# Output stage: the variances of the layer norm are computed on POOL instead of VectorE

**Profile.** How to read it: one execution, slowest core, us unless ns; L and a number is a source line. 1 busy time by engine, 2 the same in 40 slices (tenths; PEclk the granted TensorE clock), 3 DMA queues, 4 the chain that set the end, 5 groups by cost and what they waited for, 6 DMA issues and landing times.

```text
span 1653.9 us, 26969 instructions
## 1 busy us (share of the span) xinstructions
PE 1322.3 (80%) x7117; PEld 1009.6 (61%) x7117; DVE 1358.5 (82%) x5739; ACT 933.8 (56%) x2450; POOL 1139.2 (69%) x1199
## 2 busy tenths in 40 slices
PE   4777877868888487286499999999999848988893
PEld 3555555545666375275377777777777637777672
DVE  6676867686866897796389999999999967999995
ACT  1666666664544365264135555556557624888885
POOL 6776766767777777777755777777777749566630
PEclk9888887789988655555799999999999958999997
DMA  4666668887765498265234444444444456888862
GB/s 135 201 217 217 196 211 248 263 266 225 224 204 171 146 330 278 89 205 171 81 96 129 143 144 144 144 144 141 138 150 136 149 181 247 304 296 292 288 227 90
DMA packets 234441, 316.92 MB, mean 192 GB/s; under 512 B 27002, under 2 KB 156870, under 8 KB 234288
## 3 DMA queue, kind: packets, MB, share of 16 engines
q1 hardware_dynamic: 188312, 207.29, 39.9%
q0 software_dynamic: 31488, 56.69, 11.6%
q10 hardware_dynamic: 14488, 51.22, 7.8%
HBM read 168.82 MB, written 154.13 MB: 195 GB/s over the span
## 4 chain that ended last, share of the span: by engine, by line
DVE 32%; PE 30%; DMA 9%; POOL 9%; issue 9%; ACT 8%; SPq 1%; ACTq 1%; DVEq 0%; POOLq 0%
PE ps_p_g L1464 13%; POOL gathered_f L686 7%; PE ps_x_g L1468 5%; DMA gathered_f<-in_x,gather_idx 3%; ACT xin_f L908 3%; DVE even_g L1725 3%; DMA xd_kept<-gathered_f 3%; PE ps_u_o L2032 3%; DVE odd_g L1725 3%; PE ps_qkv_f L809 2%; DVE rows L1196 2%; DMA x_table<-xin_f 2%; ACT rows L2064 2%; DVE rows L2149 2%; DVE st_f L263 2%
## 5 line engine op out<-in xcount | busy, mean ns | idle before, releaser
L686 POOL DMA_INDIRECT gathered_f<-in_x,gather_idx x392 | 373.1, 952 | 155.1 <-issue 110.9
L1464 PE MATMUL ps_p_g<-bases_sb_g,gathered_t_g 128*128 128x384 f32 (+1 forms) x1176 | 376.5, 455 | 2.7 <-DVE odd_g L1725 0.9
L1464 PEld LDWEIGHTS ps_p_g<-bases_sb_g,gathered_t_g 128*128 128x128 f32 x1176 | 206.6, 190 | 113.1 <-DVE odd_g L1725 13.3
L1357 POOL DMA_INDIRECT delta_table<-rows,scatter_idx x197 | 207.4, 1053 | 63.2 <-issue 56.6
L1384 POOL DMA_INDIRECT gathered_g<-x_table,gather_idx x196 | 191.7, 978 | 83.5 <-issue 57.3
L695 POOL DMA_INDIRECT x_table<-rows,scatter_idx x197 | 201.7, 1024 | 65.7 <-issue 62.5
L1725 DVE SCALAR_TENSOR_TENSOR even_g<-ps_p_g,coef,even_g 128x128 f32<-128x128 f32 x588 | 205.5, 349 | 50.5 <-ACT odd_g L1550 49.7
L2177 POOL TENSOR_TENSOR rows<-rows,a_all_o 128x256 f32<-128x256 f32 x196 | 160.9, 854 | 110.1 <-DMA rows<-delta_table 91.7
L1725 DVE SCALAR_TENSOR_TENSOR odd_g<-ps_p_g,coef,odd_g 128x128 f32<-128x128 f32 x588 | 203.8, 347 | 0.0
L1549 ACT ACTIVATE even_g<-ps_p_g,coef 128x128 f32<-128x128 f32 x196 | 71.9, 367 | 167.9 <-PE ps_p_g L1464 139.3
L2064 ACT ACTIVATE rows<-rows,shift_o,rstd_o 128x128 f32<-128x128 f32 x392 | 160.3, 483 | 2.0 <-ACT rows L2064 1.4
(11 more groups left out here) (363 smaller groups left out, 2918.2 us busy)
## 6 DMA issues: line engine op xcount, KB each, us to landing
sums_table<-rows SPq DMA_DIRECT2D x98, 256.0 KB, 4.6
xin_f<-in_x SPq DMA_DIRECT2D x48, 512.0 KB, 4.2
x_table<-xin_f ACTq DMA_DIRECT2D x48, 512.0 KB, 4.5
delta_table<-rows SPq DMA_DIRECT2D x48, 512.0 KB
xg_g<-x_table SPq DMA_DIRECT2D x48, 512.0 KB, 4.5
rows<-x_table SPq DMA_DIRECT2D x48, 512.0 KB, 5.5
rows<-delta_table SPq DMA_DIRECT2D x48, 512.0 KB, 6.7
out<-rows ACTq DMA_DIRECT2D x48, 512.0 KB, 6.0
```

Source lines behind the costliest of these rows:

```text
L686: nc.gpsimd.indirect_dma_start(out=ends[:, s, e, j, :], out_offset=None, in_=m["x"][:, :], in_offset=bass.IndirectOffsetOnAxis(ap=gather_i ...
L1357: nc.gpsimd.indirect_dma_start(out=m["delta_table"][:, :], out_offset=bass.IndirectOffsetOnAxis(ap=scatter_idx[:, col:col + 1], axis=0), i ...
L1464: mm(ps_p[:, j % 2, k, 0:b - a], ends_t[:, i % 2, j * P:(j + 1) * P], bases_sb[:, a:b], start=True, stop=True).then_inc(based[k][j % 2], 1)
```

**Old kernel.**

| | before |
|---|---|
| median of 3 runs | 1650.44 us (1649.79 to 1656.58) |
| the profiled execution | 1655.61 us, span 1653.9 us |
| busy share of the span | PE 80%, PEld 61%, DVE 82%, ACT 56%, POOL 69% |
| 1480 to 1520 us (output stage), busy of 40 us | PE 35.32, DVE 39.53, ACT 33.21, POOL 25.98 |
| the same stretch, clock and DMA | granted clock 1.00, DMA share 0.87, 298 GB/s |

**Computes.**

```python
def _layernorm(x, axis=-1, eps=1e-05):
    m = jnp.mean(x, axis=axis, keepdims=True)
    v = jnp.var(x, axis=axis, keepdims=True)
    return (x - m) / jnp.sqrt(v + eps)

x = _layernorm(x + _L0_gnn_ref(...), axis=-1)
# in _L1_gnn_ref, ft is the aggregated messages times norm, then
#   ft = ft + w_bias + x @ w_loop
#   mu = jnp.mean(ft, axis=0); var = jnp.mean((ft - mu) ** 2, axis=0)
#   ft = bn_gamma * (ft - mu) / jnp.sqrt(var + EPS) + bn_beta
#   return jax.nn.relu(ft)
x = _layernorm(x + _L1_gnn_ref(...), axis=-1)
```

**Patch.** POOL waits for the turn's statistics, makes sums and differences of the even and odd parts and the variance out of them in six instructions (the last four chained by semaphores), and then scales the delta rows of the turn three ahead. The mean sums now lie in SBUF (`means`) where they lay in PSUM. VectorE keeps `bn_stats`, the reciprocal and the shift. Before, POOL scaled as soon as delta had landed, up to eight turns ahead.

```diff
-    def sums():
-        return nc.vector.tensor_reduce(part[:, 0:2, :].rearrange("p k n -> p n k"), halves[:, :, 1:3, :], AX.X, ALU.add)
-
-    def differences():
-        stt(diff, st[:, :, 4], -2.0, part[:, 0, :], ALU.mult, ALU.add)
-        return stt(part[:, 2, :], st[:, :, 4], -2.0, part[:, 0, :], ALU.mult, ALU.add)
-
-    def square():
-        return stt(diff, diff, D / 4.0, part[:, 2, :], ALU.mult, ALU.mult)
-
-    def finish():
-        return tt(var, diff, part[:, 1, :], ALU.add)
...
-                    stt(shift[:, q4, :], mv[:, q4, 0, :], -0.5, rstd[:, q4, :], ALU.mult, ALU.mult)\
+                    stt(shift[:, q4, :], means[:, q4, :], -0.5, rstd[:, q4, :], ALU.mult, ALU.mult)\
                         .then_inc(scale_ready[q4], 1)
...
+            def variances(t):
+                s4, u4 = t.slot(4), t.uses(4)
+                link = LoopChain(pool, s_stat, STATS, t.g)
+                sums = st[:, s4, :, :]
+                pool.wait_ge(s_measured, t.g + 1)
+                if u4 > 0:
+                    pool.wait_ge(scale_ready[s4], u4)
+                nc.gpsimd.tensor_tensor(means[:, s4, :], sums[:, :, 1], sums[:, :, 4], ALU.add)
+                nc.gpsimd.tensor_tensor(spread[:, s4, :], sums[:, :, 2], sums[:, :, 5], ALU.add)
+                link(nc.gpsimd.tensor_tensor(diff[:, s4, :], sums[:, :, 1], sums[:, :, 4], ALU.subtract))
+                link(nc.gpsimd.tensor_tensor(scaled[:, s4, :], diff[:, s4, :], quarter[:, :], ALU.mult))
+                link(nc.gpsimd.tensor_tensor(square[:, s4, :], scaled[:, s4, :], diff[:, s4, :], ALU.mult))
+                nc.gpsimd.tensor_tensor(var[:, s4, :], square[:, s4, :], spread[:, s4, :], ALU.add)\
+                    .then_inc(zed[s4], 1)
...
             pool.wait_ge(s_ready, 1)
-            each_turn(scale)
+            for g in range(AHEAD):
+                scale(turn_at(g))
+            for g in range(NG):
+                variances(turn_at(g))
+                if g + AHEAD < NG:
+                    scale(turn_at(g + AHEAD))
```

More of the change, by code:

```diff
@@ L1909, in _ @@
                 .then_inc(s_var, 1)
[L1912 to L1920, removed]
-    def sums():
-        return nc.vector.tensor_reduce(part[:, 0:2, :].rearrange("p k n -> p n k"), halves[:, :, 1:3, :], AX.X, ALU.add)
-    def differences():
-        stt(diff, st[:, :, 4], -2.0, part[:, 0, :], ALU.mult, ALU.add)
-        return stt(part[:, 2, :], st[:, :, 4], -2.0, part[:, 0, :], ALU.mult, ALU.add)
-    def square():
-        return stt(diff, diff, D / 4.0, part[:, 2, :], ALU.mult, ALU.mult)
-    def finish():
-        return tt(var, diff, part[:, 1, :], ALU.add)
-    return rows, sums, differences, square, finish
 def output(nc, m):
@@ L1967, in output @@
         diff = sb("diff", [P, 4, CH])
+        means = sb("means", [P, 4, CH])
+        spread = sb("spread", [P, 4, CH])
+        scaled = sb("scaled", [P, 4, CH])
+        square = sb("square", [P, 4, CH])
+        quarter = sb("quarter", [P, CH])
         var = sb("var", [P, 4, CH])
@@ L1974, in output @@
         ps_a = ps("ps_a", [P, 512])
-        ps_m = ps("ps_m", [P, 512])
-        mv = ps_m[:, 0:4 * CH * 3].rearrange("p (s k j) -> p s k j", s=4, k=3)
         turned, turned_sb, lin = (sems(n) for n in ("turned", "turned_sb", "lin"))
@@ L1980, in output @@
             sems(n, 4) for n in ("zed", "sd_ready", "scale_ready", "normed", "x_out"))
-        s_add, s_relu, s_stat, s_rstd, s_rows, s_sqrt, s_sqrt_done, s_a, s_bc, s_ready, s_tail = (
-            sems(n, 1)[0] for n in ("add", "relu", "stat", "rstd", "rows", "sqrt", "sqrt_done", "a", "bc", "ready", "tail"))
+        s_add, s_relu, s_stat, s_rstd, s_rows, s_sqrt, s_sqrt_done, s_a, s_bc, s_ready, s_tail, s_measured, s_quarter = (
+            sems(n, 1)[0] for n in ("add", "relu", "stat", "rstd", "rows", "sqrt", "sqrt_done", "a", "bc", "ready", "tail", "measured", "quarter"))
         sent1, s_stats1 = m["layer1_sems"]
         block = m["block"]
-        STATS = 4
+        STATS, AHEAD = 3, 3
         @block.sync
@@ L2107, in _, with measure @@
             tt(w_scaled[:, :], m["wloop_sb"][:, :], a_all[:, :], ALU.mult).then_inc(s_ready, 1)
[L2109 to L2112, removed]
+            def measure(t, a, b):
+                for j in range(a, b):
+                    last = nc.vector.bn_stats(st[:, t.slot(4), j, :], z[:, t.slot(4), j, :])
+                return last
             def step(t, p):
                 halves = [slice(h * G, (h + 1) * G) for h in range(2)]
[L2117 to L2122, removed]
                 if t:
@@ L2129, in step @@
                     dve.wait_ge(d_scaled[s8], u8 + 1)
[L2130 to L2140, removed]
+                    for h in range(2):
+                        add(tt(z[:, s4, halves[h], :], ps_u[:, s, halves[h], :], delta[:, s8, halves[h], :], ALU.add),
+                            wait=False)
                     add.wait(1)
@@ L2143, in step @@
                         .then_inc(s_relu, 1)
[L2144 to L2147, removed]
                     add.wait(2)
@@ L2150, in step @@
                         .then_inc(x_used[s8], 1)
+                    dve.wait_ge(s_relu, t.g + 1)
+                    measure(t, 0, G)
+                    dve.wait_ge(x_used[s8], u8 + 1)
+                    measure(t, G, CH).then_inc(s_measured, 1)
                 if p:
[L2152 to L2161, removed]
+                    q4 = p.slot(4)
                     dve.wait_ge(sd_ready[q4], p.uses(4) + 1)
@@ L2179, in scale, with turn_at @@
                 last.then_inc(d_scaled[s8], 1)
+            def variances(t):
[12 more added lines that the diff above has]
+                    .then_inc(zed[s4], 1)
+            def turn_at(g):
+                return Turn(g // UNROLL, g % UNROLL)
             pool.wait_ge(m["renewed"], 1)
+            nc.gpsimd.memset(quarter[:, :], D / 4.0).then_inc(s_quarter, 1)
+            pool.wait_ge(s_quarter, 1)
             pool.wait_ge(s_ready, 1)
-            each_turn(scale)
+            for g in range(AHEAD):
[4 more added lines that the diff above has]
+                    scale(turn_at(g + AHEAD))
 def kernel(**inputs):
```

**Forecast.** The prediction took VectorE's turn in the output stage as the bound: 4.74 - 0.37 + 0.7 = 5.07 us, 0.19 us shorter, over 48 intervals 9 us, so 1641 us, range 1629 to 1655.

**After the run.** Run time went down by 1.3%.

| | before | after |
|---|---|---|
| median | 1651.15 us (4 runs, 1649.79 to 1656.58) | 1645.49 us (4 runs, 1626.08 to 1662.12) |
| the profiled execution | 1655.61 us, span 1653.9 us | 1638.1 us, span 1636.3 us |
| ratio after / before | | 0.9866, 95% interval 0.9829 to 0.9904 |
| first to last turn of the output stage, 48 intervals | 255.03 us, 5.31 us each | 230.38 us, 4.80 us each |

The four times after are 1626.08, 1638.10, 1652.88 and 1662.12 us, and the ratio counts only the first two, since executions more than 1.5% above the fastest are left out of it; the medians of all four have a ratio of 0.9966. Whether the other two are chance or a property of the kernel is a question for the experiments.

The account below looks back on a forecast made before the run.

Parts of the forecast that it names:

- VectorE sets the pace at 5.26 us, 4.74 of it its own work: Output stage: VectorE has no idle time in a 5.26 us turn; 0.52 us of it is relus stretched while POOL scales.
- The five instructions are worth 0.37 us of VectorE's stream: Output stage: five short instructions removed from VectorE overlap their neighbours, so they take about 0.37 us a turn.
- POOL will scale right after the variances, over both relus, at a cost of 0.7 us: Output stage: the change fixes when POOL scales, stretching both relus by 0.7 us a turn instead of 0.52.
- The predicted turn of 5.07 us: Output stage: VectorE's turn after the change, 4.74 - 0.37 + 0.7 = 5.07 us, 0.19 us shorter.
- The predicted 1641 us: Whole kernel: time after the change, from 9 us gained over 48 intervals of the output stage.
- ScalarE would need 4.83 us alone, and its wait for the variances goes: Output stage: ScalarE loses its 0.43 us wait a turn, since POOL can begin the variances right behind the statistics.
- The shift stays as it is: Output stage, VectorE: the prediction has no term for any change in the shift, so no size.
- The six POOL instructions take 1.3 us: Output stage: six tiny POOL instructions, 0.10 us each, with three chained waits between them, estimated at 1.3 us a turn.
- The slower case: Output stage: POOL sets the pace at 5.5 us a turn, about 1662 us; chance 0.13 of slower by over 0.5%.

**Why the prediction was right in time and wrong in mechanism.**

The main cause first. A turn of the output stage (5.26 us) was VectorE's own 4.74 us plus 0.52 us by which its two relu instructions were stretched while POOL scaled. The change takes 0.45 us of VectorE's own work away, and, in about half of the executions, it also sets POOL's scaling behind the relus, so that they need 0.69 us each instead of 0.88 and 1.02. Then ScalarE, at 4.81 us, sets the pace, and the kernel takes 1624.7 to 1638.1 us. In the other half the times are 1651.1 to 1662.1 us, the time of before: a trace with the same instructions and one more wait on POOL, which did not act, had the scaling on top of both relus, 1.25 and 1.21 us, and 5.39 us a turn. No trace of the changed kernel itself in its upper group was taken; that it is this order is inferred from that trace, from the distance (that trace's output stage is 26.2 us longer than the changed kernel's, 292.5 against 266.2 us, and the groups are 25.6 us apart), and from the kernel with a wait that keeps scalings off the relus, whose four times were all 1626.8 to 1632.3 us.

The sum closes to 0.05 us in every trace, as VectorE's turn without scaling plus the stretch of each relu over 0.68 and 0.69 us, and what else is read from the rows:

| kernel | alone | relus stretched by | other | sum | measured turn |
|---|---|---|---|---|---|
| before | 4.74 | 0.20 + 0.33 | | 5.27 | 5.26 |
| changed | 4.29 | 0.00 + 0.00 | shift 0.29, wait for TensorE 0.18 | 4.76 | 4.81 |
| scaling on top of the relus | 4.29 | 0.57 + 0.52 | | 5.38 | 5.39 |
| VectorE's work put back | 4.74 | 0.26 + 0.45 | | 5.45 | 5.46 |
| variances left out, early scaling | 4.29 | 0.09 + 0.36 | shift 0.10 | 4.84 | 4.89 |
| changed, scaling kept behind the relus | 4.29 | 0.00 + 0.00 | shift 0.34, wait for TensorE 0.12 | 4.75 | 4.80 |
| before, scaling moved behind the relus | 4.74 | 0.00 + 0.00 | wait for TensorE 0.23 | 4.97 | 4.95 |

("Measured turn" of before is 200 us over 38 turns in mid-stage.)

Point by point:

- *VectorE sets the pace at 5.26 us, 4.74 of it its own work.* Right. It is 4.74 us again with the short instructions put back, and 4.29 us with them gone.
- *The five instructions are worth 0.37 us of VectorE's stream.* Right for the instructions themselves, 0.37 us by the steps of a late turn. But 4.74 - 4.29 = 0.45 us went: another 0.07 us lies between the shift and the next addition, 0.18 us with the five on VectorE (in the kernel before, and with them put back) and 0.11 us without. The rows do not name its cause. With them gone, no variances computed and POOL scaling as before, the kernel took 1637.7 us against 1653.7.
- *POOL will scale right after the variances, over both relus, at a cost of 0.7 us.* This is the step that failed, twice. In the traced executions the cost is 0, since POOL runs late and its scaling lies beside `bn_stats`; in the other order it is 1.09 us. The predicted turn of 5.07 us was the steady turn of no trace. The predicted 1641 us lies between the groups, where no execution fell in 14; that the median of a few executions comes near it (1645.5 and 1644.1 us) is luck, since it mixes two orders of which neither takes that time.
- *ScalarE would need 4.83 us alone, and its wait for the variances goes.* Right in the number: 4.81 us in the changed kernel, with and without the wait that keeps scalings off the relus, its wait for the variances gone, and ScalarE's normalising of the rows alone now holds 64.5% of the stage's chain of waits. The reason given, that POOL begins the variances right behind the statistics, does not hold in the traced order: it begins them 1.2 us later, and they are still in time. ScalarE's turn was priced but not used in the sum, where it became the lower bound.
- *The shift stays as it is* (the prediction has no term for it). Missed: beside a scaling it takes 0.46 us instead of 0.17 since the means lie in SBUF. It cost nothing only because ScalarE set the pace: 4.29 + 0.29 = 4.58 us is below 4.81.
- *The six POOL instructions take 1.3 us.* Right where nothing is in their way: 1.34 us from the start of the first to the start of the scaling. When they meet the relus it is 2.08 us. The single one was mis-sized, 0.20 us and not 0.10; the first three, without a wait between them, follow each other at 0.17 us, those chained by a semaphore at 0.28.
- *The slower case: 0.3 us for each small instruction, scalings stretched to 3.7 us, 5.5 us a turn.* Near the 5.39 us of the order with the scaling on top, for the wrong reason. The scalings over the relus do take 3.7 us (3.69), but a small instruction in that order costs 0.17 to 0.28 us and POOL has 0.36 us a turn to spare; the turn of 5.39 us comes from VectorE's relus.

The traces also show where the orders part. In the second turn POOL's scaling and VectorE's first relu come up within 0.04 us of each other. In the one trace with the scaling 0.04 us ahead, 46 turns from there took 5.37 to 5.41 us each; in the two traces of the changed kernel, with the relu 0.01 and 0.03 us ahead, POOL was delayed, fell 1.2 us behind the statistics, and stayed there. Counted from the stage's first addition, that relu starts at 5.76 us in all three. The scaling starts at 5.72 us in the first and at 5.77 and 5.79 us in the others, because the very first relu, which runs beside one of POOL's first scalings, took 0.94 us in the first and 0.99 and 1.01 us in the others, and the statistics, and with them POOL's variances, come after it. That this alone decides is read from three traces, not tested. Both orders hold themselves: late, POOL has next to no idle time, and its small instructions, not the relus, are held up; early, POOL waits 0.36 us a turn for the statistics and begins in step with VectorE. Putting the short instructions back on VectorE delayed the relu by 0.23 us past the scaling, and all ten executions took 1651.0 to 1663.1 us.

The Trainium skill, in "SBUF — State Buffer", section "SBUF: two separate sides", says that VectorE and GpSimd share one pair of ports as an exclusive lock, held for a whole instruction by whoever starts first, and that a VectorE instruction with two SBUF inputs takes part in it against a GpSimd instruction that reads SBUF. The traces agree: the relus (two SBUF inputs) are stretched, the additions with one input in PSUM stay at 0.68 to 0.69 us in every run, and the shift beside a scaling went from 0.17 to 0.46 us when its mean moved from PSUM to SBUF. Who starts first goes unhindered: the relu that was 0.01 us ahead took 0.68 us and the scaling instruction beside it 1.26 instead of 0.73; with the scaling 0.04 us ahead it was the scaling that took 0.73 and the relu 1.23.

**What to carry to other kernels.**

When two engines hold each other up, the first question is not how much work to move but when each of them runs: one wait that placed POOL's scaling behind VectorE's two-input instructions, with a lead of three turns, won 19 us of 1654 without moving an instruction to another engine. It won in all four executions, where the change gained in half of 14. Look for the engine's own time in a stretch where the other is idle (4.74 against 5.26 us); the difference is the most that placing can win, and here the turn came down to 4.95 us. If two engines meet within a few hundredths of a microsecond and both orders sustain themselves, the time can have two values, a median hides them, and a wait that forbids the bad order can be worth nearly as much as the work taken away (16 us here): it brought the changed kernel from a median of 1644.6 us in 14 executions to 1630.2 us in four, with 5.6 us between its fastest and slowest execution instead of 34 to 36.

**What the hardware showed unexpectedly.**

- Two engines can hold each other up in turn: four scalings take 2.79 us away from the relus and 3.69 us over two of them, and a relu 0.68 us away from the scalings and up to 1.25 beside them.
- Two programs that differ by one wait that did not act settled into turns of 4.81 and 5.39 us. Their traces part at a difference of 0.05 us in the second turn, and each holds its turn to 0.02 us in nearly every one of some 40 turns.
- A tiny POOL instruction of 8 elements a row takes 0.20 us, but 0.52 to 0.58 on average when it meets a relu. A tiny VectorE instruction beside a scaling took 0.17 us with one operand in PSUM (46 of them in the kernel before with its scaling moved, 0.166 to 0.168 us each) and 0.45 us on average with both in SBUF (46 in the changed kernel).
- At 334 GB/s and a DMA share of 0.95 the faster turn still had no wait of POOL for its delta rows; before the change the same stretch moved 298 GB/s.
